# The four one-column operations between two counting passes of a top-k search, on GpSimd instead of ScalarE

### What does this kernel compute?

```python
dots = jnp.einsum('bthd,bsd->bths', qi, ki)
idx_scores = (jax.nn.relu(dots) * wi[:, :, :, None]).sum(axis=2)
causal = jnp.triu(jnp.ones((s, s), dtype=bool), 1)
masked_scores = jnp.where(causal[None], -jnp.inf, idx_scores)
_, top_idx = jax.lax.top_k(masked_scores, K)              # K = 128
allow = jnp.zeros((b, s, s), dtype=bool).at[...].set(True)   # at top_idx
scores = jnp.einsum('bthd,bshd->bhts', q, k) / jnp.sqrt(jnp.float32(DK))
scores = jnp.where(allow[:, None], scores, -jnp.inf)
attn = jax.nn.softmax(scores, axis=-1)                    # 16 heads of 16
out = jnp.einsum('bhts,bshd->bthd', attn, v).reshape(b, s, D)
```

### Which lines change?

The threshold's update between two counting passes moves from ScalarE (`trial`) to GpSimd (`narrow` and `threshold`). On GpSimd the comparison and its scaling are one operation, the last half step is folded into the second, and the first threshold is computed behind the starting range. GpSimd takes the update of pass k at the place of that pass in the plan, when the pass has been counted; ScalarE waits for the semaphore `ranged` ahead of each trial.

```diff
                     link(pool.tensor_scalar(curve[:, 0:1], terms[:, 1:2], -1.0, terms[:, 2:3], ALU.add, ALU.mult))
-                    pool.tensor_scalar(v[:, 0:1], exceeds[:, 0:1], 0.5, None, ALU.subtract).then_inc(ranged, 1)
+                    link(pool.tensor_scalar(v[:, 0:1], exceeds[:, 0:1], 0.5, None, ALU.subtract))
+                    threshold()
+
+                def threshold():
+
+                    link(pool.tensor_scalar(at[:], v[:], curve[:, 0:1], curve[:, 1:2], ALU.mult, ALU.add))
+                    pool.tensor_tensor(minus_t[:], at[:], v[:], ALU.mult).then_inc(ranged, 1)
+
+                def narrow(u, k):
+
+                    n, step = st.width(u), 0.5 ** (k + 1)
+                    pool.wait_ge(counted, COUNTS * (nth(u) - 1) + 3 + k)
+                    link(pool.tensor_scalar(side[:], f[:, u % 2:u % 2 + 1], float(2 * TOPK - 1 - n), 2 * step, ALU.is_gt, ALU.mult))
+                    link(pool.tensor_scalar(v[:], side[:], v[:, 0:1], last_half - step if k == TRIALS else -step, ALU.add, ALU.add))
+                    threshold()
...
                         elif e == ("c", 2):
                             set_range(u + 1)
+                        elif e[0] == "c" and 3 <= e[1] < COUNTS - 1:
+                            narrow(u + 1, e[1] - 2)
...
-                def trial(u, k):
-
-                    if k == 0:
-                        act.wait_ge(ranged, nth(u))
-                    else:
-                        link(act.activation(side[:], f[:, u % 2:u % 2 + 1], ACT.Sign, bias=minus_most[:, st.tile(u):st.tile(u) + 1]))
-                        link(act.activation(v[:], side[:], ACT.Identity, bias=v[:, 0:1], scale=0.5 ** (k + 1)))
-                    if k == TRIALS:
-                        link(act.activation(v[:], v[:], ACT.Identity, bias=last_half[:, 0:1]))
-                    link(act.activation(at[:], v[:], ACT.Identity, bias=curve[:, 1:2], scale=curve[:, 0:1]))
-                    link(act.activation(minus_t[:], at[:], ACT.Identity, scale=v[:, 0:1]))
-
                 def count(u, k):
...
                     if k >= 3:
-                        trial(u, k - 3)
+                        act.wait_ge(ranged, (TRIALS + 1) * (nth(u) - 1) + k - 2)
```

More of the change, by code:

```diff
@@ L440, in attention @@
     key_step, block_step, ranks = tables[:, 0:P], tables[:, P:P + NT], tables[:, P + NT:P + NT + RANKS]
-    minus_most = tables[:, P + NT + RANKS:]
     st = Steps()
@@ L481, in attention @@
         at = columns(1)
-        last_half = columns(1)
+        last_half = 0.5 ** (TRIALS + 1)
         minus_t = columns(1)
@@ L514, in attention @@
         counted, ranged, pool_chain = sem("counted"), sem("ranged"), sem("pool_chain")
-        act_chain = sem("act_chain")
         consts_set, bad_done, long_way = sem("consts_set"), sem("bad_done"), sem("long_way")
@@ L716, in _ @@
                 dve.memset(zero_bias[:], ZERO).then_inc(consts_set, 1)
-                dve.memset(last_half[:], 0.5 ** (TRIALS + 1)).then_inc(consts_set, 1)
                 for e in st.dots(0) + st.dots(1):
@@ L803, in _ @@
                     set_range(0)
+                    for k in range(1, TRIALS + 1):
+                        narrow(0, k)
                 for u in range(NT):
@@ L879, in count @@
                         act.wait_ge(causal_done, nth(u))
-                        act.wait_ge(consts_set, 3)
+                        act.wait_ge(consts_set, 2)
                     if k == COUNTS - 1 and u >= 1:
```

### Where does the old version spend its time?

How to read it: one execution, slowest core, us unless ns; L and a number is a source line. 1 busy time by engine, 2 the same in 40 slices (tenths; PEclk the granted TensorE clock), 3 DMA queues, 4 the chain that set the end, 5 groups by cost and what they waited for, 6 DMA issues and landing times. The chain is left out here.

```text
span 2459.4 us, 28328 instructions
## 1 busy us (share of the span) xinstructions
PE 1888.0 (77%) x9164; PEld 712.3 (29%) x9164; DVE 1389.4 (56%) x3176; ACT 1550.7 (63%) x2876; POOL 590.8 (24%) x738
## 2 busy tenths in 40 slices
PE   3834677778888789995834777878888789995997
PEld 2511122222322223333511222222322223333333
DVE  4506688677788780004416687778788770005445
ACT  1318888777677845662328888677788836663443
POOL 2603333333334000002613343334334000000000
PEclk9965688898899999997965687898899999997998
DMA  2782001100200000002881002000200000002002
GB/s 67 130 145 30 15 3 22 29 3 3 36 11 1 1 1 18 1 1 68 156 131 18 14 5 28 21 3 3 38 9 1 1 2 18 1 1 87 0 1 69
DMA packets 77565, 73.19 MB, mean 30 GB/s; under 512 B 6960, under 2 KB 74800, under 8 KB 77408
## 3 DMA queue, kind: packets, MB, share of 16 engines
q1 hardware_dynamic: 77408, 71.29, 15.4%
HBM read 45.52 MB, written 25.17 MB: 29 GB/s over the span
## 5 line engine op out<-in xcount | busy, mean ns | idle before, releaser
L821 ACT ACTIVATE prob<-ring 128x1024 f32<-128x1024 f32 (+3 forms) x640 | 552.3, 891 | 366.8 <-PE ring L953 366.2
L677 DVE CUSTOM_DVE_ANT_0 work<-ring,work 128x1024 bf16<-128x1024 f32 (+7 forms) x768 | 667.0, 909 | 163.0 <-PE ring L1014 159.6
L952 PE MATMUL ring<-Q,K 99*128 99x512 bf16 (+3 forms) x1280 | 465.2, 372 | 79.4 <-ACT prob L821 32.9
L1014 PE MATMUL ring<-K,Q 96*128 96x512 bf16 (+3 forms) x1280 | 376.0, 387 | 144.8 <-DVE mx L677 45.9
L953 PE MATMUL ring<-maskT,hide 128*128 128x512 fp8e4 (+3 forms) x1280 | 461.3, 369 | 0.0
L786 POOL TENSOR_TENSOR sc<-sc,relu 128x512 f32<-128x512 f32 (+3 forms) x234 | 262.6, 1122 | 477.9 <-DVE relu L666 356.6
L966 PE MATMUL pO<-prob,V 128*32 128x512 f32 (+3 forms) x2560 | 315.6, 568 | 19.3 <-ACT prob L821 19.3
L896 ACT ACTIVATE unread<-sc,small 128x256 fp8e4<-128x256 f32 (+14 forms) x240 | 301.2, 1255 | 7.8
L952 PEld LDWEIGHTS ring<-Q,K 99*128 99x128 bf16 x1280 | 130.9, 103 | 368.8 <-ACT prob L821 159.2
L1014 PEld LDWEIGHTS ring<-K,Q 96*128 96x128 bf16 x1280 | 93.9, 101 | 486.0 <-DVE mx L677 188.6
L942 PE MATMUL ring<-kiT,qi_t 64*128 64x512 f32 (+3 forms) x624 | 190.1, 693 | 42.9 <-DMA qi_t<-qi_scratch 18.6
(11 more groups left out here) (163 smaller groups left out, 2197.7 us busy)
## 6 DMA issues: line engine op xcount, KB each, us to landing
qk_parts<-stage SPq DMA_DIRECT2D x16, 768.0 KB, 7.6
K<-qk_parts SPq DMA_DIRECT2D x48, 256.0 KB, 11.2
Q<-qk_parts SPq DMA_DIRECT2D x48, 256.0 KB, 10.9
xn<-x_dram SPq DMA_DIRECT2D x8, 512.0 KB, 6.4
qi_scratch<-qi SPq DMA_DIRECT2D x8, 512.0 KB, 9.2
xg<-x_dram SPq DMA_DIRECT2D x8, 512.0 KB, 3.9
x_scratch<-xg SPq DMA_DIRECT2D x8, 512.0 KB, 2.9
x<-x_scratch SPq DMA_DIRECT2D x8, 512.0 KB, 5.6
```

Of the source, the lines that this page charges most:

```text
L677: dve.tensor_tensor_reduce(out=junk[:, c % 2, 0:w], in0=view(key, w), in1=bias[:, k * PW:k * PW + w], scale=1.0, scalar=-3.0e38, op0=ALU.a ...
L821: act.activation(prob[:, (2 * n + p) % 4, :, c0:GW], ring[slot][:, :, c0:GW], ACT.Exp, scale=float(DK) ** -0.5).then_inc(taken["exp"], 1)
L952: pe.matmul(r[:, a, c0:GW], K99[:, h, j * P:(j + 1) * P], Q99[st.side(g)][:, h, c0:GW], start=True, stop=False)
L1014: mm = pe.matmul(r[:, c // 512, 0:cw], Q99[st.side(g)][0:KR, h, t * P:(t + 1) * P], K99[0:KR, h, k * PW + c:k * PW + c + cw], start=True, ...
```

### How long did it take before?

| | |
|---|---|
| time, median of 3 runs | 2461.97 us (2445.6 to 2467.0) |
| profiled execution, span | 2459.4 us |
| mean granted clock of TensorE | 0.868 |
| TensorE matmul busy | 1888.0 us (77%) |
| VectorE busy | 1389.4 us (56%) |
| ScalarE busy | 1550.7 us (63%) |
| GpSimd busy | 590.8 us (24%) |

### What did the forecast say?

TensorE, VectorE and ScalarE share the long stretch, waiting over the PSUM ring. 55 us a batch gained, less 5 and a few for delayed updates: about 46 a batch, 92 in all, giving 2370 us, range 2290 to 2455.

### What happened to the run time?

The edit cost 4.7% of the run time.

The kernel after takes 2572.81 us (2568.39 to 2576.28) against 2458.0 us before (medians of four runs each): ratio 1.0471, 95% interval 1.0445 to 1.0497. It is slower by 4.7%. The profiled execution has a span of 2574.5 us beside 2459.4 us, a difference of 115 us.

A forecast was written before the change was run, and what follows sets the result against it.

The forecast's parts named there:

- the two chains are about equally long: Each trial's update: four one-column GpSimd operations near 1.25 us, as a latency no shorter than ScalarE's 1.27 us.
- the serial stretch: First 100 us of a batch's search, a chain without exponentials: gains nothing, may lose 5 us a batch.
- GpSimd's chain is mostly hidden: Long 580 us stretch: GpSimd busy 198 us, exponentials between most passes, so its updates mostly cost no time.
- 45% of ScalarE's freed time: Long stretch, 11 of 15 tiles: some 45% of 122 us leaving ScalarE is path, 55 us a batch.
- The other side: GpSimd updates in order with head sums: ScalarE waits about 1.5 us for most trials, about 2500 us; slower 0.10.

### Why was the prediction wrong?

**The main cause.** In the search for a threshold, ScalarE counts, the next threshold is worked out, and ScalarE counts again, eight times a tile. After the change GpSimd works the threshold out, and it takes its instructions in the order of the plan. There the additions of the heads' index scores stand between the updates, up to 4.9 us for two heads and two key steps, while the counting pass beside them takes 0.6 to 2.1 us. A finished count therefore waits for a sum, and ScalarE for the update behind it. In tiles 2 to 8 the wait ahead of an update rose from at most 0.45 us a trial to between 0.71 and 1.19 us, and the stretch that searches tiles 2 to 9 became 54.6 us longer in the first batch and 51.9 us in the second, out of 115 us in all. With the additions cut to one column each and their order and semaphores kept, the kernel with updates on GpSimd took 0.9891 of the time before (interval 0.9853 to 0.993) instead of 1.0471; the same cut with the updates on ScalarE gave 0.9977. With the updates of tiles 1 to 8 put back on ScalarE, and the sums at full length, it took 1.0047.

The Trainium skill, page "PSUM — Partial Sum Buffer", section "Engine vs sequencer instructions", says that the queues of ScalarE, VectorE and GpSimd are strict FIFO. The trace agrees: in the kernel after, an update whose count had ended at 397.47 us started at 401.25 us, behind additions that stood ahead of it in the order, two of which began only at 398.78 and 400.12 us.

**Right: the two chains are about equally long.** The prediction held four operations on GpSimd to be no shorter than four on ScalarE. In the early tiles they measured 1.34 us on GpSimd and 1.41 us on ScalarE; with the hand-over there and back an undisturbed trial takes 1.53 us from count to pass instead of 1.44 us.

The Trainium skill, page "ScalarE: Activation LUTs", section "Rules for kernel authors", budgets about 0.3 us for an ACTIVATE with a pointer bias. The trace before agrees for 128 x 1 operations: 0.29 us, and 0.39 us where the scale was a column as well.

**Wrong: the serial stretch ends after 100 us.** The prediction confined the chain without exponentials to the first 100 us of the search and gave it a loss of at most 5 us a batch. The searches of tiles 2 to 4, which hold no exponential, lost 19 us in the first batch by themselves. The searches of tiles 5 to 8, which do hold some, are chains too: in that of tile 7 some intervals between two passes hold no exponential and the others one, of 0.36 to 0.58 us, and the steps between the choices of tiles 4 and 8 grew by 5 to 10 us each. Up to the choice of tile 9 the loss was 52 to 55 us a batch, against the 5 us that were allowed for.

**Wrong: GpSimd's chain is mostly hidden.** The prediction held that exponentials would hide the updates on GpSimd, since that engine was busy only 198 of 580 us. A mean share is not slack at the place where it is needed: the sums come in bursts of up to 4.9 us, and a trial that meets one waits for the rest of it. ScalarE stood idle ahead of its trial passes for 478 us in all; the 332 us of work that it had been spared, with the idleness around it, had taken 414 us.

**Wrong: 45% of ScalarE's freed time lies on the path.** The prediction counted 55 us a batch in the tiles with exponentials. With the updates left out on both engines the whole kernel took 2368 us in its single run, 87 us less than before: in the first batch 21.5 us of that lie in the searches of tiles 2 to 9 and 17.5 us in those of tiles 10 to 15. The 92 us that were forecast for moving the updates are thus about what leaving them out altogether brings. In tiles 10 to 15, 17 us a batch is what ScalarE's freed time is worth, as the kernel with one-column sums shows (364.8 us instead of 382.1); the kernel after got 2.5 of them. Its updates there wait 1.21 to 1.97 us a trial in tiles 10 to 14, against 0.24 to 0.82 us with the one-column sums.

**The other side was named, with too small a chance.** The prediction told of updates in order behind the sums as its strongest rival, with ScalarE waiting about 1.5 us for most trials and the time near 2500 us, and gave slower one chance in ten. That mechanism is the one that the runs show; the time was still 73 us too low. ScalarE waits 1.77 us for a trial on the mean, 1.5 us of which an undisturbed hand-over takes too. What was not asked is how many microseconds of sums the plan puts between two updates, against the pass beside which they can run. The page of before had the numbers: additions of 1.12 us on the mean, three of them (first line) and two key steps (one of them in the second line) for each 512 keys.

```profile
L786 POOL TENSOR_TENSOR sc<-sc,relu 128x512 f32<-128x512 f32 (+3 forms) x234 | 262.6, 1122 | 477.9 <-DVE relu L666 356.6
...
L792 POOL TENSOR_TENSOR sc<-sc,tables 128x512 f32<-128x512 f32 (+3 forms) x78 | 87.5, 1122 | 6.1
```

**Not a cause.** VectorE's busy time is the same before and after, in tiles 2 to 9 (209.27 and 209.05 us) and in tiles 10 to 15 (300.11 and 299.82 us), so GpSimd's added work does not slow it. Nor did the updates hold up the index scores: for the sums of its tile ScalarE's first pass waited 30.1 us in all before and 30.2 us after. TensorE's granted clock fell from 0.75 to 0.69 in tiles 2 to 9 and its matmuls took 9 us longer there; with one-column sums it was at 0.75 again with the updates still on GpSimd, so it goes with the longer waits and not with the place of the updates. How much it adds to the loss was not measured. Of the 8.4 us between the last choice of the first batch and the first of the second, 7.0 us are the longer search of tile 1.

### What carries over to other kernels?

Before a dependent chain is moved to an idle engine, ask what else that engine has in its order between two links of the chain, and how long the longest such piece is against the work that can run beside it; the mean busy share does not tell. Moving work off a busy engine can hardly pay more than taking it away would: a variant with the work left out shows about where the ceiling is, and here it was 87 us, in one run, for some 330 us of operations. The numbers suggest that short updates and long sums can share an engine if the sums are cut or placed so that each piece fits beside a pass; that was not tried here.

### What did the runs show of the hardware?

The one-column operations of the update cost about the same on both engines: 0.19 to 0.34 us on GpSimd and 0.29 to 0.39 us on ScalarE, with some 0.1 us of gap between dependent ones on GpSimd and 0.03 us on ScalarE. The hand-over between them is short, about 0.1 us each way in the search of tile 7 (394.69 to 394.79 us to GpSimd, 396.13 to 396.22 us back).
